# Re-ordering the set-up of a fused latent-attention kernel: who rotates four queries, and when values and absorbed weights are made

### What is the reference?

```python
q_c = _rmsnorm(hidden_states @ w_q_a, g_q_a)
q = (q_c @ w_q_b).reshape(B, S, N_HEADS, QK_DIM).transpose(0, 2, 1, 3)
q_nope, q_rope = (q[..., :NOPE], q[..., NOPE:])
ckv = hidden_states @ w_kv_a
k_latent, k_rope = (ckv[..., :KV_LORA], ckv[..., KV_LORA:])
kv = (_rmsnorm(k_latent, g_kv_a) @ w_kv_b).reshape(B, S, N_HEADS, NOPE + V_DIM).transpose(0, 2, 1, 3)
k_nope, v = (kv[..., :NOPE], kv[..., NOPE:])
q_rope = q_rope * cos + _rotate_half(q_rope) * sin
k_rope = k_rope * cos + _rotate_half(k_rope) * sin
scores = jnp.einsum('bhqd,bhkd->bhqk', q, k) * scale      # q, k: nope part beside rotary part
attn = jax.nn.softmax(jnp.where(causal, scores, min), axis=-1)
out = jnp.einsum('bhqk,bhkd->bhqd', attn, v)
x = x + ga * (out.transpose(0, 2, 1, 3).reshape(B, S, N_HEADS * V_DIM) @ w_o)
h = _layernorm(x, axis=-1) * (1 + cb) + sb
x = x + gb * _L0_ffn_ref(h, ffn_weight, ffn_bias)          # fp8 round trip of h and weight
```

### What does the change do?

The plan of the first group is laid out anew, and the order in some engines' streams with it.

- The second-half queries of the first group (q 4 to 7) move from steps -3 to 0 to steps -1 to 2, and their rotated half is made by VectorE (two more multiplications of 32 rows each out of PSUM with the sine table) where ScalarE swapped and GpSimd multiplied. Their rounding follows two steps after them (three before). The first wide maxima start at step 4 (3 before).
- The absorbed weights of groups 1 to 4 are made at steps -4, -3, -2 and 0 (steps -2, 6, 8 and 10 before); the gates and second modulation at steps 1 and 2 (12 and 13 before).
- The value tiles v8 to v15 (second half of the heads) are made in the first group's steps -1 to 15; before, in the second group's steps 2 to 20. v4 to v7 move a few steps too. The value product now has the 64 rows of the latent and the 64 rotary rows of the key as contraction, the latter against zero rows of the weight.
- GpSimd copies the last rotary weights ahead of the first adds, and its second power (the root mean squares of the second half of the tokens) behind them; with it go the second key rotation and the scaling on VectorE (to steps -4) and the turning of those latents on TensorE and ScalarE (from step -5 and -4 to -2).

```diff
--- before.py
+++ after.py
@@ -99,10 +99,7 @@
     for qt in range(3):
         for i in maxima_of(qt):
             put(-4 + qt, "m", 0, i)
-        if qt:
-            put(-4 + qt, "q", 0, HG + qt - 1)
-    put(-1, "q", 0, HG + 2)
-    wide_first = (3, 3, 3, 4, 4, 4, 5, 5,  6, 6, 7, 7, 8, 8, 9, 9,
+    wide_first = (4, 4, 4, 4, 5, 5, 5, 5,  6, 6, 7, 7, 8, 8, 9, 9,
                   10, 11, 11, 12, 13, 13, 14, 15,  16, 17, 17, 18, 19, 20, 21, 22)
     wide_then = (0, 0, 1, 1, 2, 2, 3, 3,  4, 5, 5, 6, 6, 7, 8, 8,
                  9, 10, 10, 11, 11, 12, 13, 13,  14, 15, 16, 17, 18, 19, 20, 21)
@@ -110,7 +107,8 @@
     m_first = (22, 23, 24, 25, 26, 27, 27, 28, 29, 30, 31, 32, 33, 34, 34, 35)
     for i, at in zip(maxima_of(3), (0, 0, 1, 1)):
         put(at, "m", 0, i)
-    put(0, "q", 0, HG + 3)
+    for i in range(HG):
+        put(i - 1, "q", 0, HG + i)
     for g in range(NG):
         for i, at in zip(range(N_EARLY, len(ROWMAX)), wide_then if g else wide_first):
             put(g * NU + at, "m", g, i)
@@ -119,11 +117,10 @@
                 put(g * NU + at, "q", g + 1, i)
             for i in range(N_EARLY):
                 put(g * NU + (16 + i if g else m_first[i]), "m", g + 1, i)
-    for at, what in ((6, ("a", 2)), (8, ("a", 3)), (9, ("v", 4)), (10, ("a", 4)), (11, ("v", 5)), (12, ("gate", 0)),
-                     (13, ("mod2", 0)), (15, ("v", 6)), (21, ("v", 7))):
+    for at, what in ((-4, ("a", 1)), (-3, ("a", 2)), (-2, ("a", 3)), (-1, ("v", 8)), (0, ("a", 4)), (1, ("gate", 0)),
+                     (2, ("mod2", 0)), (3, ("v", 9)), (3, ("v", 10)), (6, ("v", 4)), (6, ("v", 11)), (8, ("v", 5)),
+                     (10, ("v", 12)), (12, ("v", 6)), (12, ("v", 13)), (14, ("v", 14)), (15, ("v", 15)), (17, ("v", 7))):
         put(at, what[0], 0, what[1])
-    for i, at in enumerate((2, 6, 8, 10, 12, 14, 18, 20)):
-        put(NU + at, "v", 0, NT + i)
     last = (NG - 1) * NU
     put(last + 4, "b", NG - 1, 0)
     for t in range(NT):
@@ -156,7 +153,7 @@
 
 def turned(g, i):
 
-    return g * NPJ + i + 1 - HG
+    return (g - 1) * NPJ + i + 1
 
 
 GATE_STEPS = [NU + u for u in (4, 6, 11, 13, 15, 17, 20, 22, 23, 26, 27)]
@@ -165,20 +162,20 @@
 def to_round(s):
 
     found = []
-    for delay in (HI_DELAY, HI_DELAY - 1):
+    for delay in (HI_DELAY, 2):
         for kind, g, i in STEPS.get(s - delay, ()):
             early = g == 0 and i >= HG
-            if kind == "q" and (g > 0 or i >= HG) and early == (delay == HI_DELAY - 1):
+            if kind == "q" and (g > 0 or i >= HG) and early == (delay == 2):
                 found.append((g, i))
     return found
 
 
 PE_JOBS = (("mod1", 7), ("x00", 0), ("x01", 1), ("x10", 2), ("x11", 3), ("lat0", 4), ("lat1", 5), ("abs0", 3), ("lat2", 6),
-           ("qT0", 1), ("kT0", 0), ("lat3", 7), ("qT1", 1), ("kT1", 0), ("v0", 6), ("v1", 7), ("v2", 6), ("v3", 7), ("abs1", 6))
+           ("qT0", 1), ("kT0", 0), ("lat3", 7), ("v0", 1), ("v1", 0), ("v2", 1), ("v3", 0), ("qT1", 6), ("kT1", 7))
 BANK = dict(PE_JOBS)
 JOB_NO = {name: n for n, (name, _) in enumerate(PE_JOBS)}
 DVE_READS = ("mod1", "x00", "x10", "lat0", "lat1", "qT0", "kT0", "lat2", "lat3", "qT1", "kT1")
-ACT_READS = ("x01", "x11", "abs0", "v0", "v1", "v2", "v3", "abs1")
+ACT_READS = ("x01", "x11", "abs0", "v0", "v1", "v2", "v3")
 
 
 def build(nc, x_d, wa_d, wqT_d, wkT_d, wrope_d, wrot_d, wv_d, wo_d, fwT_d, fb_d, cols_d, wmod1_d, wmod2_d, wgate_d,
@@ -252,8 +249,8 @@
         fill2 = sb("fill2", [P, 752], F32, setup)
         wmod2 = sb("wmod2", [P, KH, 2 * HID], F32, setup)
         gtmp = sb("gtmp", [P, 2, 2 * HID], F32, setup)
-        kT = sb("kT", [KVL, S], F32, setup)
-        wv = sb("wv", [KVL, NH * VD], F32, setup)
+        kT = sb("kT", [P, S], F32, setup)
+        wv = sb("wv", [P, NH * VD], F32, setup)
         gate_a = sb("gate_a", [P, HID], F32, setup)
         csil_bc = sb("csil_bc", [P, KH, P], F32, setup)
         cexp = sb("cexp", [P, KH], F32, setup)
@@ -449,19 +446,23 @@
             nc.gpsimd.tensor_copy(w_abs[:, 0:HG, KVL:DK], wrope[:, 0:HG, :]).then_inc(rope_w, 1)
             in_turn(rope_w, 1)
 
-            for h in range(2):
+            def root(h):
+
                 pool.wait_ge(*front[0])
                 pool.wait_ge(mean_sq, h + 1)
                 nc.gpsimd.tensor_tensor(rms[:, h, :, :], sums[:, h, :, :], mhalf[:, 0:NT].rearrange("p (a t) -> p a t", a=2),
                                         ALU.pow).then_inc(rms_ready, 1)
                 in_turn(rms_ready, h + 1)
-                if h == 0:
-                    pool.wait_ge(*front[0])
-                    nc.gpsimd.tensor_copy(w_abs[:, HG:NH // 2, KVL:DK], wrope[:, HG:NH // 2, :]).then_inc(rope_w, 1)
-                    in_turn(rope_w, 2)
-            pool.wait_ge(*front[0])
-            nc.gpsimd.tensor_copy(w_abs[:, NH // 2:, KVL:DK], wrope[:, NH // 2:, :]).then_inc(rope_w, 1)
-            in_turn(rope_w, 3)
+
+            def rope_weights(n, heads):
+
+                pool.wait_ge(*front[0])
+                nc.gpsimd.tensor_copy(w_abs[:, heads, KVL:DK], wrope[:, heads, :]).then_inc(rope_w, 1)
+                in_turn(rope_w, n)
+
+            root(0)
+            rope_weights(2, slice(HG, NH // 2))
+            rope_weights(3, slice(NH // 2, NH))
 
             def add(g, i):
 
@@ -469,7 +470,7 @@
                 n = g * NPJ + i + 1
                 half = swapped[KVL:DK, i % NSW, :]
                 pool.wait_ge(*front[0])
-                if n > HG:
+                if n > NPJ:
                     pool.wait_ge(swap_done, turned(g, i))
                     nc.gpsimd.tensor_tensor(half, half, tab_sin[KVL:DK, c * CH:(c + 1) * CH], ALU.mult).then_inc(sin_done, 1)
                 pool.wait_ge(sin_done, n)
@@ -527,6 +528,7 @@
                 if s == START + HG:
                     remainder(0, 0)
                     remainder(0, 1)
+                    root(1)
                 for g, i in to_round(s - 1):
                     remainder(g, i)
                 if s in GATE_STEPS:
@@ -586,12 +588,11 @@
                 if g == 0:
                     wait_read(act, "abs0")
                     act.wait_ge(rope_w, 1)
-                elif g == 1:
-                    wait_read(act, "abs1")
-                    act.wait_ge(rope_w, 3)
                 else:
                     act.wait_ge(side_taken, act_piece("a", g))
-                    act.wait_ge(q_hi_done, (g - 1) * NPJ)
+                    act.wait_ge(rope_w, 3)
+                    if g > 1:
+                        act.wait_ge(q_hi_done, (g - 1) * NPJ)
                 nc.scalar.activation(wst_hi[:, g % 2, :].rearrange("p (h n) -> p h n", h=HG),
                                      w_abs[:, g * HG:(g + 1) * HG, :], ACT.Copy).then_inc(w_hi, 1)
 
@@ -605,7 +606,7 @@
                 wait_job(f"kT{c}")
                 b = ps[:, BANK[f"kT{c}"], :]
                 nc.scalar.activation(k_hi[:, part], b, ACT.Copy, scale=cols[:, 3:4]).then_inc(k_hi_ready, 1)
-                nc.scalar.activation(kT[:, part], b[0:KVL, :], ACT.Copy, scale=cols[0:KVL, 3:4]).then_inc(kT_ready, 1)
+                nc.scalar.activation(kT[:, part], b, ACT.Copy, scale=cols[:, 3:4]).then_inc(kT_ready, 1)
 
             latent_heads(0)
             for t in range(4, NT):
@@ -673,6 +674,9 @@
             for s in STEPS:
                 if 0 <= s + LAG < NALL:
                     probabilities(s + LAG)
+                if s == START + HG:
+                    for t in range(4):
+                        take_value(t)
                 if s < 0:
                     for kind, g, i in STEPS.get(s - 1, ()):
                         if tile_end(kind, i):
@@ -680,19 +684,12 @@
                 for kind, g, i in STEPS.get(s - 1, ()):
                     if kind == "q" and g == 0 and i < HG:
                         round_q(g, i)
-                    elif kind == "q":
+                    elif kind == "q" and g > 0:
                         swap(g, i)
                     elif kind in TAKEN_BY_ACT:
                         take(kind, i)
-                if s == START + 4:
+                if s == -2:
                     latent_heads(1)
-                elif s == START + 5:
-                    for t in range(4):
-                        take_value(t)
-                elif s == START + 7:
-                    wait_job("abs1")
-                    dst, src = absorbed(1, ps[:, BANK["abs1"], :])
-                    nc.scalar.activation(dst, src, ACT.Copy).then_inc(act_read, 1)
                 for g, i in to_round(s):
                     round_q(g, i)
                 if s == 0:
@@ -870,7 +867,7 @@
                     pe.wait_ge(side_taken, act_pieces(seq - NM))
                     return
                 pe.wait_ge(side_free, dve_pieces(seq - NM))
-                if kind == "q" and g * NPJ + i >= HG:
+                if kind == "q" and g > 0:
                     pe.wait_ge(swap_done, turned(g, i))
 
             def piece(kind, g, i):
@@ -908,7 +905,7 @@
                 qt, kt = UNITS[u]
```

(39 more changed lines are left out.)

### What does the profiler show before the change?

The page is one execution under the profiler, slowest core; times in us unless marked ns, Lnnn a source line. Parts: engine busy times, 40 slices in busy tenths (PEclk is TensorE's granted clock), DMA queues, the critical chain, the costliest instruction groups (busy, mean ns, idle before and its releaser), DMA issues.

```text
span 469.7 us, 9555 instructions
## 1 busy us (share of the span) xinstructions
PE 418.8 (89%) x3546; PEld 310.0 (66%) x3546; DVE 348.0 (74%) x808; ACT 242.2 (52%) x523; POOL 194.0 (41%) x160
## 2 busy tenths in 40 slices
PE   3984688889999999999999999999999999999813
PEld 3763475667667776667777677776777777777601
DVE  5564526652779788889779899689898678986667
ACT  1333446332668656656846676757667523334140
POOL 2218049001557728856707651726562502111112
PEclk9986679888899999999999999999999999999955
DMA  8930000000000000000000000000000200000002
GB/s 272 264 147 0 1 0 2 2 0 1 1 1 2 1 1 1 2 2 0 1 1 2 2 1 2 2 1 1 2 1 1 88 5 1 1 0 1 2 0 89
DMA packets 6399, 10.69 MB, mean 23 GB/s; under 512 B 657, under 2 KB 4338, under 8 KB 6354
## 3 DMA queue, kind: packets, MB, share of 16 engines
q1 hardware_dynamic: 5922, 9.50, 6.6%
q10 hardware_dynamic: 432, 0.59, 0.4%
HBM read 9.04 MB, written 1.05 MB: 21 GB/s over the span
## 4 chain that ended last, share of the span: by engine, by line
PE 75%; DVE 10%; issue 6%; ACT 5%; POOL 2%; DMA 1%; ACTq 0%; DVEq 0%; POOLq 0%
PE ps L953 10%; PE ps L830 10%; PE ps L925 9%; PE ps L928 8%; PE ps L927 8%; PE ps L926 8%; PE ps L841 4%; PE ps L963 3%; PE ps L797 3%; PE ps L809 2%; PE ps L930 2%; PE ps L768 2%; ACT shift L641 2%; PE ps L810 2%; PE ps L811 2%
## 5 line engine op out<-in xcount | busy, mean ns | idle before, releaser
L671 ACT ACTIVATE probs<-ps 128x512 f32<-128x512 f32 x180 | 106.6, 595 | 166.6 <-PE ps L928 125.6
L474 POOL TENSOR_TENSOR swapped<-swapped,tab_sin 64x512 f32<-64x512 f32 x36 | 47.2, 1310 | 154.5 <-ACT swapped L625 154.3
L1175 DVE CUSTOM_DVE_ANT_0 ps<-ps,mask 128x128 f32<-128x128 f32 (+3 forms) x160 | 77.9, 495 | 28.4 <-PE ps L830 27.9
L830 PE MATMUL ps<-k_hi,q_hi 128*128 128x512 f32 (+2 forms) x240 | 83.6, 400 | 6.7 <-ACT swapped L625 3.7
L925 PE MATMUL ps<-q_hi,k_hi 128*128 128x512 f32 x180 | 78.3, 435 | 2.8 <-ACT shift L641 2.5
L928 PE MATMUL ps<-shift,ones_r 128*128 128x512 f32 x180 | 72.2, 401 | 0.0
L927 PE MATMUL ps<-q_hi,k_lo 128*128 128x512 f32 x180 | 71.9, 399 | 0.0
L926 PE MATMUL ps<-q_lo,k_hi 128*128 128x512 f32 x180 | 71.8, 399 | 0.0
L1239 DVE TENSOR_TENSOR added<-added,probs 128x512 f32<-128x512 f32 x70 | 69.2, 988 | 1.1 <-DVE added L1239 0.5
L1247 DVE RECIPROCAL rec<-ps 128x128 f32<-128x128 f32 x40 | 38.2, 956 | 36.5 <-PE ps L963 36.3
L830 PEld LDWEIGHTS ps<-k_hi,q_hi 128*128 128x128 f32 x240 | 44.5, 197 | 28.2 <-issue 15.9
(11 more groups left out here) (165 smaller groups left out, 555.1 us busy)
## 6 DMA issues: line engine op xcount, KB each, us to landing
wqT<-in_wqT_dram SPq DMA_DIRECT2D x5, 288.0 KB, 11.3
x<-in_x_dram SPq DMA_DIRECT2D x2, 512.0 KB, 5.1
x<-in_x_dram SPq DMA_DIRECT2D x1, 1024.0 KB, 5.7
out_dram<-oT SPq DMA_DIRECT2D x4, 256.0 KB, 2.3
wkT<-in_wkT_dram SPq DMA_DIRECT2D x5, 192.0 KB, 11.5
wo<-in_wo_dram SPq DMA_DIRECT2D x1, 640.0 KB, 15.6
wmod<-in_wmod_dram ACTq DMA_DIRECT2D x1, 512.0 KB, 5.7
wgate<-in_wgate_dram SPq DMA_DIRECT2D x1, 512.0 KB, 13.7
```

What stands on the lines that cost most here:

```text
L671: nc.scalar.activation(probs[:, u % NP_, :], score_bank(u), ACT.Exp, scale=SCALE).then_inc(exp_done, 1)
L830: return nc.tensor.matmul(b[:, 0:wide], q_hi[g % 2][:, j, qt * P:(qt + 1) * P], k_hi[:, k0:k0 + wide], start=True, stop=True)
L1175: last = V.tensor_tensor_reduce(b[:, 0:w], b[:, 0:w], mask[:, CH - w:], 1.0, LOWEST, ALU.add, ALU.max, accum_out=dst)
```

### What were the times without the change?

| | |
|---|---|
| median of three runs | 469.56 us (468.84 to 472.33) |
| profiled execution: its own time, its span | 471.48 us, 469.7 us |
| TensorE matmul busy | 418.8 us, 89% of the span |
| VectorE, ScalarE, GpSimd busy | 348.0, 242.2, 194.0 us |
| share of the chain that ended last: TensorE, VectorE, ScalarE, GpSimd | 75%, 10%, 5%, 2% |
| granted TensorE clock, mean | 0.934 of full |
| TensorE busy and clock, 35 to 45 us | 4.73 of 10 us, 0.68 |
| the same, 45 to 55 us | 7.49 of 10 us, 0.50 |
| the same, 55 to 65 us | 7.42 of 10 us, 0.67 |
| the same, 75 to 85 us | 7.54 of 10 us, 1.00 |
| the same, 109 to 125 us | 15.93 of 16 us, 0.85 |
| the same, 200 to 300 us | 98.22 of 100 us, 1.00 |

### What happened to the run time?

The kernel now needs 4.2% less time.

The changed kernel takes 450.62 us (median of four runs, 449.9 to 452.57), where the kernel before takes 470.94 us beside it: a ratio of 0.9579, 95% interval 0.9524 to 0.9633, so 20.3 us less. The same code timed again beside the later runs took 452.28 us against 468.78 us: ratio 0.9656, interval 0.9615 to 0.9697, 16.5 us less. The forecast was 458.5 us with 451 to 466, so 11 us less: the right way, and too little, as 16.5 to 20.3 us came; the first median lies just under the range, the second in it.

What follows compares the result with a forecast made beforehand. TensorE was taken to set the pace from the second group on, and a chain of waits the set-up. Gains of 3.5 (power), 3.5 (absorbed weights), 3 (values) and 1 (clock) made 11 us, so 458.5 us, range 451 to 466.

Steps and rivals of the forecast that it cites:

- the set-up behind the first row maximum: Set-up up to the first value product: no gain of its own; absorbed weights move where TensorE idled half the time.
- The second power: Set-up: GpSimd's second power no longer holds the first adds, first maxima near 41 us, 3.5 to 4 us gained.
- The absorbed weights: Three more leave the first group's steps 6 to 10 (5.4 us) for the set-up: net 3 to 4 us gained.
- The values: Eight values, 6.5 to 7 us, leave the full second group; the first absorbs perhaps half: net 3 us gained.
- VectorE's turning: First group's four queries: VectorE gains two multiplications of some 0.7 us each, no engine is full; no term in the sum.
- The clock: First group, uncertain: denser set-up work and no later absorbed weights bring back 1 to 2 of about 3 us lost.
- The slower outcome that was feared: Steps -1 to 4: VectorE frees side banks late, TensorE idles at half clock, 473 us; chance of over 1% slower 0.04.

### Why the prediction had the direction right and the size wrong

**The main cause.** More than half of the gain is TensorE's idle time in the set-up. From the first query projection to the first value product of the attention the kernel took 39.9 us and takes 29.7 us, and TensorE's idle time in it falls from 11.8 to 3.3 us. That is 10.2 of the 18.2 us by which the traces differ from the first projection to the end of the second group of heads; the second group of heads gives 6.0 us and the first 1.9 us. About half of the 10.2 us goes back to one wait: GpSimd's second power had made four adds, their roundings and so the first row maxima wait for VectorE's sums. With that power put back ahead of the adds in the changed kernel, and with it only VectorE's key rotation, in which its sums are finished, and the key remainder ahead of that, the set-up took 5.1 us more and that whole part of the kernel 6.5 us more.

**The step that failed: the set-up behind the first row maximum.** Laid over the parts of the kernel, the terms of the prediction make a set-up about 2 us shorter (3.5 to 4 us from the power, less some 2 us for absorbed weights that move there), a first group some 3 us shorter and a second group 6.5 to 7 us shorter. The two groups gave 1.9 and 6.0 us. The set-up gave 10.2 us: 4.0 us ahead of the first row maximum, as forecast, and 6.2 us behind it, where the forecast had a small loss. The prediction followed the power's wait up to the first maximum and put the rest at nothing. Behind it TensorE had waited 2.6 us for a side bank that ScalarE's swap held and 2.4 us for a bank of the values, and had made four value products for 2.50 us at half clock; in the changed kernel the two waits are gone and the four products run ahead of the maximum. Which of the moves did this stays open. None of five parts put back one at a time made that stretch longer than 17.9 us, where it takes 17.7 us in the changed kernel and 23.9 us in the one before: the power gave 17.3 us, the turning by ScalarE and GpSimd 16.8, late absorbed weights 11.7, the values in the second group 17.2, products of 64 rows 17.9. What is left is the later place of queries 4 to 7, the later turning of the second half of the latents, and the first values ahead of the maxima, and none of these was undone.

**The second power: right up to the first maximum.** The prediction gave it 3.5 to 4 us, by the earlier adds against the values that now stand ahead of the maxima. The first row maximum came 4.0 us earlier after the first projection. Put back it cost 6.5 us by the trace, 1.3 us of it in the first group of heads at a somewhat lower clock: in the new order TensorE then waits 6.8 us for ScalarE to take the first values, a wait that the old order did not have there.

**The absorbed weights: the net as forecast.** Forecast 3 to 4 us net. Its gross sum was added up a little low: 1.57, 2.51 and again 1.57 us make 5.65 us and not 5.4. Put back at their late steps, alone, they cost 3.4 us by the trace: the set-up behind the first maximum took 6.0 us less, the first group 9.7 us more (by the ratios to the kernel before, 5.1 us). Of the two pieces that this took out of the set-up one had cost 2.82 us at half clock and one 1.57 us at full clock.

**The values: two effects taken for one.** The prediction said that 6.5 to 7 us leave the full second group and the first would keep half, a net 3 us. The second group got 6.0 us shorter, but only in part by the place of the values. With the tiles put back in the second group alone that group took 71.88 us, so the place is worth 4.06 us there; the other 1.97 us of the 73.85 us before are put down to the width of the product, the one thing in which the values of that group still differ. By the medians the place is worth 0.7 to 4.3 us net, so the forecast of the net is neither borne out nor refuted.

**What the sum left out: 64 against 128 rows.** The prediction had no term for the wider contraction. With 64 rows put back, alone, the kernel took 455.56 us against 452.28 us for the changed one on the same chip, and 4.8 us more by the trace, at a lower clock in the first group (0.93 instead of 0.98). One tile cost 0.39 us more at full clock, for the same 320 columns: the value product began 0.27 instead of 0.18 us after the product ahead of it, and the next product 0.73 instead of 0.29 us after the value product. The Trainium skill, TensorEngine Tiling (Array Packing) (Key Properties under Tiling Modes), says that a change of tiling mode drains TensorE; the trace agrees in that the extra time stood on both sides of the product with 64 rows and went with the second 64 rows, but it does not show the drain itself. The prediction took 0.73 us for two such products as plain work; with 128 rows the product behind them starts after 0.29 us. Eight tiles in the full second group cost 0.25 us each by the difference of two kernels, so 0.39 us is not the price in every place.

**VectorE's turning: put at nothing, and worth something.** The prediction gave it no term: "none is full there". No engine was full, but the path mattered: with ScalarE and GpSimd turning those four queries again, alone, the kernel took 455.35 us, and the first group was 4.5 us longer. TensorE was idle 2.3 us more in it: it waited 2.3 us for ScalarE's swap, and longer for the shifts and the rounded queries, which stand behind the swap in ScalarE's stream. The other 2.2 us are the same products at a clock of 0.95 instead of 0.98.

**The clock.** The prediction gave 1 to 2 us, called uncertain. The first group's clock rose from 0.93 to 0.98, and it got 1.9 us shorter, which is little more than the 1.5 us by which that group differed between two executions where nothing in it was changed. The kernel before with some 3.5 us of repeated products in TensorE's longest wait took 468.86 us, against 468.78 us without them, at a higher clock ahead of the first maximum, because it waited there; the clock behind it stayed at 0.62. What the clock is worth beside the moved work in the first group isn't separated: the undone parts each change both. The slower outcome that was feared (VectorE frees the side banks late) showed only as 1.5 us of TensorE's waiting for VectorE at 61 us.

**Effects that overlap.** By the traces the parts undone one at a time cost 6.5 (power), 3.4 (absorbed weights), 3.3 (turning) and 4.8 us (rows); with 4.1 us for the values' place in the second group that makes 22 us, more than the 18.2 us of the whole. So they are not shares that add up, and that the sum passes 18.2 us does not mean that every part of the gain was found: each trace is one execution, with its own clock in the first group.

**Executions of one code.** Two traces of the changed kernel agree within 0.1 us from the first query projection to the end of the second group (188.57 and 188.68 us) and differ by 3.7 us ahead of it (25.12 and 28.78 us). The same 16 latent products took 3.19 us in one and 4.70 us in the other. The Trainium skill, TensorE: Matmul & The Clock Gate (What's actually happening), says that the number of slow products at a kernel's start, and how long one takes, differ from run to run of one kernel. The two traces agree in the times of the products; but their granted clock reads 1.00 in both until 25 us, so that the clock is the reason is not shown. Such a difference may be part of why the kernel was 20.3 us faster in one timing and 16.5 us in the other; the runs that were not profiled don't tell.

### What carries over to other kernels?

Price a stretch by the wait that ends last in it, and then go on to the next wait: in this set-up no engine was full, and putting one late producer (a power on GpSimd) back in front of four short adds cost more by the trace, 6.5 us, than any single piece of moved work; but 6.2 us more lay in waits behind it that a forecast up to the first of them did not reach. Who does a side step matters even where all engines have idle time, since a slow two-engine path holds the bank and all that stands behind it in the stream (2.3 us more of idle TensorE here). Before two traces of different kernels are subtracted, cut both at the same marks and take out the stretch in which no instruction differs: here that removed 3.4 us which the change had not made.

### What did the runs show of the hardware?

- A value tile (two products of 320 columns) with 64 contraction rows between products with 128 cost 0.39 us more than one padded to 128 rows with zero weights, at full clock (1.57 against 1.18 us over the same neighbours).
- The start of the same code differs between executions: 57 products from 10 to 20 us in one and 40 in another, with a granted clock that reads 1.00 in both, and a first query projection at 25.12 or 28.78 us.
- Fuller use did not by itself hold the clock: in the changed kernel TensorE was busy 17.54 of 17.70 us ahead of the first value product with a mean clock of 0.67, and at 0.50 from 36 to 48 us although it was busy all through the last ten of these; with two pieces of 16 small products fewer there it was busy 9.71 of 11.71 us at 1.00, in another execution.
- The clock of the same instructions in the same order also differed between executions: from the first query projection to the first row maximum it was 0.91 in the changed kernel (12.00 us) and 1.00 in the runs with late absorbed weights (11.60 us) and with ScalarE's turning (11.58 us), whose edits lie behind that stretch.
